# First attention: ten warming products between the query-bias products and the first turning

## Chip, cores and metric

One Trainium2 chip with two dies of four cores each; the program runs on all eight cores. The metric is the device time in microseconds of the slowest core.

## What is computed

Two layers of a Perceiver-like block over x (4 batches of 128 rows, 512 wide) and a context ctx (4 batches of 2048 rows). Layer 0: cross attention, linear attention with a running sum over the sequence, a mixture of 8 experts (2 chosen); layer 1: cross attention with 16 heads, causal attention, a quantized feed-forward part. The edit touches only the first step:

```python
x = x + L0_xattn(ctx, ctx, layernorm(x))
# inside:
q = query @ W1.T + b1
k = key @ W2.T + b2
attn = softmax(q @ k.T / 32)           # over the 2048 context rows
out = (attn @ value) @ W3.T            # value is the context itself
```

## The kernel before

Each core computes the first attention for all four batches (the later linear attention needs them), its own batch last; from there on each core keeps one batch, and the two cores of a batch share the last feed-forward part by halves.

In the first attention, k isn't built. The kernel multiplies q by W2 first, so that scores are products of that with the transposed context, and what b2 contributes is one number per query row, the *query bias*, q times b2. Products with the context are made of three products each of rounded high parts and rest parts (`three`, L615 to L617): ScalarE copies the high part (L1026), VectorE subtracts it for the low part (L1406 for the transposed context, L1424 for its rows).

TensorE runs its own list, in this order:
1. warming products (`keep_clock`), turning of the normalized x, projection of q (L615 to L617), product with W2;
2. `a_scores(0)`: eight half chunks of 256 context rows into banks 0 to 3;
3. `a_query_bias` (L607): four batches by four products, one column wide, for batch 0 into bank 4 and for the others into bank 7;
4. `a_turn(0)` (L667): the exponentials of batch 0 are transposed, in four groups of four; groups 0 and 3 go to bank 5, 1 to bank 6, 2 to bank 7;
5. for each further batch: `a_scores(b)`, `a_mix(b - 1)` (weights times context, L680 to L688), `a_turn(b)`.

The other engines follow by semaphores. VectorE finds the largest scores (L1451), takes the bias (L1455 and L1467) and forms the shift of the exponentials; ScalarE makes these (L1115), and a turning waits for them. ScalarE copies each turned group (L1026), VectorE subtracts it (L1437), and the fourth group of a turning waits for VectorE's work on the first, since both use bank 5. SP's queue loads the context in an order written out by hand, each load once the tile that it overwrites is free.

`keep_clock(i, n)` issues n products of the identity with itself into the first 128 columns of bank i. Nothing reads them. It stands at seven places of the kernel before: twice ahead of the first projection, and at five places in later stages, none of them in the first attention's loop.

Of the kernel before, what the change touches and what calls it, by code (L numbers as in the profile page):

```python
# [50 lines left out]
def build(nc, a, out, stages=LAST):  # L51
    ctx = ExitStack()
    with ctx:
# [33 lines left out]
        def bank(i, n=1):  # L87
            return PS[:, 512 * i:512 * (i + n)]
# [494 lines left out]
        def _(pe):  # L583
# [15 lines left out]
            def keep_clock(i, n):  # L599


                for _ in range(n):
                    pe.matmul(bank(i)[:, 0:P], ident[:, :], ident[:, :], start=True, stop=True)  # L603
# [36 lines left out]
            def a_query_bias(t, dst):  # L640

                return gemm(dst, lambda i: a_qt[:, i, P * t:P * (t + 1)], lambda i: b2c[:, i:i + 1], KC)
# [12 lines left out]
            def a_turn(b):  # L655
                for g in range(4):
                    pe.wait_ge(a_exp, 2 * b + 1 + g // 2)
                    if g == 3:
                        pe.wait_ge(a_pld, 3 * b + 1)
                    elif b == 0 and ATB[g] == 7:  # L660
                        pe.wait_ge(a_qbe, 2)
                    elif b and g == 0:
                        pe.wait_ge(a_phd, 4 * b)
                    elif b:
                        pe.wait_ge(a_pld, 3 * (b - 1) + g + 1)
                    for j in range(4):
                        last = pe.transpose(bank(ATB[g])[:, P * j:P * (j + 1)],  # L667
                                            a_p[:, CH * g + P * j:CH * g + P * (j + 1)], ident[:, :])
                    last.then_inc(a_t, 1)
# [24 lines left out]
            for t in range(1, NB):  # L694
                last = a_query_bias(t, bank(7)[:, t:t + 1])
            last.then_inc(a_qbd, 1)
            a_turn(0)
            for b in range(1, NB):
                a_scores(b)
# [1245 lines left out]
```

## Time and profile before

| | us |
|---|---|
| median of 2 runs | 650.69 |
| the two runs | 639.31 and 662.08 |
| the profiled execution's own time | 638.78 |
| its span on the slowest core (5) | 636.7 |
| spans of the eight cores | 627.5 to 636.7 |

In rows of the profile PE is TensorE's matmul, PEld its weight load, DVE VectorE, ACT ScalarE, POOL GpSimd and SP the engine whose queue issues most loads. L667 is line 667 of the kernel. PS is the accumulator memory of eight banks, AR, RR, ARR and TL are large work tiles. A matmul's time includes its passage through the array, so that neighbours overlap: the pace is the distance from start to start. The clock is a share of full speed: 1.00 is 2.4 GHz, 0.50 is 1.2 GHz.

### The profile page before, as it was taken

The page shows a single profiled execution, that of the slowest core. Times are in us where ns is not written, and L with a number is a line of the kernel's source. Part 1 is how long each engine was busy: PE and PEld are TensorE (multiplying, and loading weights), DVE is VectorE, ACT ScalarE, POOL GpSimd, SP SyncE. Part 2 cuts the span into 40 slices and gives each one's busy share as a digit, 9 for nine tenths or more (in the row PEclk, how much of TensorE's full clock was granted, in tenths as well). Part 3 has the DMA queues.
Part 4 walks back from the last instruction along what each step waited for, and adds up shares of the span by engine and source line. Part 5 has one row for each costly group of instructions (what it writes and reads, how often), then busy time and mean ns, then how long its engine had stood idle before and what let it go on. Part 6 is the DMA issues. An engine that isn't in the chain of part 4 may idle for free.

```text
span 636.7 us, 9976 instructions; the slowest of 8 cores (627.5 to 636.7 us)
## 1 busy us (share of the span) xinstructions
PE 601.6 (94%) x4130; PEld 481.9 (76%) x4130; DVE 443.2 (70%) x561; ACT 338.8 (53%) x449; POOL 18.9 (3%) x50
## 2 busy tenths in 40 slices
PE   6999999999989989999999996999999989899987
PEld 6779979786744667888888886898767668669756
DVE  5467778796547869888888884412699659864755
ACT  2557667664148367777666753674222157543515
POOL 1000000000000000000000000011021100000000
PEclk9897898989999998888888888899999989899998
DMA  6958679967900599999999972675036801419500
GB/s 199 284 190 318 223 287 302 274 240 227 355 13 0 175 320 298 340 335 329 314 319 320 318 260 106 216 253 173 20 110 200 285 2 37 167 39 342 209 0 9
DMA packets 23292, 133.85 MB, mean 210 GB/s; under 512 B 3280, under 2 KB 3536, under 8 KB 11216
## 3 DMA queue, kind: packets, MB, share of 16 engines
q1 hardware_dynamic: 19408, 115.40, 54.8%
q0 software_dynamic: 3840, 17.83, 8.4%
q8 instruction: 33, 0.54, 0.3%
q14 instruction: 11, 0.09, 0.1%
HBM read 129.94 MB, written 3.28 MB: 209 GB/s over the span
## 4 chain that ended last, share of the span: by engine, by line
PE 81%; DVE 11%; ACT 4%; issue 2%; DMA 2%; ACTq 0%; DVEq 0%
PE PS L615 14%; PE PS L617 14%; PE PS L616 13%; PE PS L607 10%; PE PS L818 3%; PE PS L912 2%; PE PS L787 2%; PE PS L789 2%; PE PS L788 2%; PE PS L898 2%; PE PS L688 2%; DVE ARR L1424 1%; PE PS L682 1%; PE PS L680 1%; PE PS L681 1%
## 5 line engine op out<-in xcount | busy, mean ns | idle before, releaser
L615 PE MATMUL PS<-RR 128*128 128x256 f32 (+1 forms) x464 | 165.0, 356 | 6.9 <-DVE RR L1650 4.1
L617 PE MATMUL PS<-RR 128*128 128x256 f32 (+1 forms) x464 | 161.0, 347 | 0.0
L616 PE MATMUL PS<-RR 128*128 128x256 f32 (+1 forms) x464 | 160.9, 347 | 0.0
L615 PEld LDWEIGHTS PS<-RR 128*128 128x128 f32 x464 | 94.6, 204 | 29.2 <-issue 8.9
L617 PEld LDWEIGHTS PS<-RR 128*128 128x128 f32 x464 | 94.5, 204 | 9.2
L616 PEld LDWEIGHTS PS<-RR 128*128 128x128 f32 x464 | 94.6, 204 | 8.6 <-issue 0.3
L1026 ACT ACTIVATE RR<-AR 128x1024 fp32r<-128x1024 f32 (+2 forms) x73 | 84.3, 1183 | 13.1 <-PE PS L617 6.1
L1026 ACT ACTIVATE ARR<-AR 128x1024 fp32r<-128x1024 f32 (+1 forms) x54 | 61.2, 1152 | 12.9 <-PE PS L682 9.1
L1026 ACT ACTIVATE AR<-PS 128x512 f32<-128x512 f32 (+1 forms) x41 | 23.5, 596 | 68.7 <-PE PS L617 65.3
L1706 DVE TENSOR_REDUCE d_mx<-PS 128x4 f32<-128x2048 f32 x15 | 34.3, 2289 | 17.3 <-PE PS L818 17.3
L1406 DVE TENSOR_TENSOR RR<-AR,RR 128x1024 fp32r<-128x1024 f32 x32 | 38.0, 1218 | 1.8 <-ACT RR L1026 1.7
L1596 DVE TENSOR_TENSOR ARR<-AR,ARR 128x1024 fp32r<-128x1024 f32 x32 | 38.9, 1216 | 0.5 <-ACT ARR L1026 0.5
L1214 ACT ACTIVATE Y<-PS 128x256 f32<-128x256 f32 x32 | 12.4, 386 | 45.2 <-PE PS L617 45.2
L607 PE MATMUL PS<-AR,TL 128*128 128x512 f32 x72 | 33.1, 621 | 2.2 <-ACT TL L1026 2.2
L603 PEld LDWEIGHTS PS<-ident 128*128 128x128 f32 x248 | 30.9, 204 | 4.5 <-POOL identb L557 2.3
L603 PE MATMUL PS<-ident 128*128 128x128 f32 x248 | 31.1, 288 | 2.4 <-POOL identb L557 2.4
L1591 DVE TENSOR_TENSOR RR<-AR,RR 128x2048 fp32r<-128x2048 f32 x14 | 32.0, 2284 | 0.0
L787 PE MATMUL PS<-ARR,XR 128*128 128x512 f32 x64 | 30.2, 472 | 0.9 <-DVE ARR L1596 0.9
L1657 DVE TENSOR_TENSOR Y<-Y,PS 128x256 f32<-128x256 f32 x32 | 13.5, 421 | 23.3 <-ACT Y L1214 23.2
L607 PEld LDWEIGHTS PS<-AR,TL 128*128 128x128 f32 x72 | 14.0, 197 | 20.0 <-issue 17.3
L789 PE MATMUL PS<-ARR,XR 128*128 128x512 f32 x64 | 27.2, 426 | 0.0
L788 PE MATMUL PS<-ARR,XR 128*128 128x512 f32 x64 | 27.2, 425 | 0.0
(248 smaller groups left out, 1015.3 us busy)
## 6 DMA issues: line engine op xcount, KB each, us to landing
AR<-in_ctx_t SPq DMA_DIRECT2D x20, 1024.0 KB, 7.3
AR<-in_moe_w SPq DMA_DIRECT2D x20, 1024.0 KB, 8.0
AR<-in_moe_w SPq DMA_DIRECT2D x32, 512.0 KB, 9.5
TL<-in_moe_w SPq DMA_DIRECT2D x12, 1024.0 KB, 7.8
AR<-in_ctx_n SPq DMA_DIRECT2D x11, 1024.0 KB, 9.3
AR<-in_l1a_w SPq DMA_DIRECT2D x3, 2048.0 KB, 12.5
TL<-in_ctx_n SPq DMA_DIRECT2D x5, 1024.0 KB, 7.2
AR<-in_l0a_w SPq DMA_DIRECT2D x4, 1024.0 KB, 16.6
```

The costliest lines, as they stand in the source:

```text
L603: pe.matmul(bank(i)[:, 0:P], ident[:, :], ident[:, :], start=True, stop=True)
L607: last = pe.matmul(dst, lhs(i), rhs(i), start=(i == 0), stop=(i == k - 1))
L615: pe.matmul(dst, lh(i), rh(i), start=(i == 0), stop=False)
L616: pe.matmul(dst, lh(i), rl(i), start=False, stop=False)
L617: last = pe.matmul(dst, ll(i), rh(i), start=False, stop=(i == k - 1))
L787: pe.matmul(dst, c_gh[s][:, k, :], c_3h[s][:, k, :], start=(j == 0 and k == 0), stop=False)
L788: pe.matmul(dst, c_gh[s][:, k, :], c_3l[s][:, k, :], start=False, stop=False)
L789: last = pe.matmul(dst, c_gl[s][:, k, :], c_3h[s][:, k, :], start=False, stop=(j == UE - 1 and k == 1))
L1026: return act.activation(dst, src, ACT.Copy)
L1406: v.tensor_tensor(a_cl[n % NHR], a_ct[n // 2 % NCH][:, n % 2, :, :], a_ch[n % NHR].bitcast(F32), ALU.subtract).then_inc(a_cld, 1)
L1596: v.tensor_tensor(c_3l[u % 2], c_w3[u % N3], c_3h[u % 2].bitcast(F32), ALU.subtract).then_inc(c_3ld, 1)
L1706: v.tensor_reduce(mx, v3(bank(0, 4), 4), AX, ALU.max).then_inc(d_mxd, 1)
```

## The change

Ten products of the identity with itself, into bank 5, after the last query-bias product and ahead of the first turning. Nothing waits for them and they wait for nothing.

```diff
             for t in range(1, NB):
                 last = a_query_bias(t, bank(7)[:, t:t + 1])
             last.then_inc(a_qbd, 1)
+            keep_clock(5, 10)
             a_turn(0)
             for b in range(1, NB):
                 a_scores(b)
```

## Rows read from the trace of the kernel before

**Rows 1.** The slowest core: its span and its mean granted TensorE clock.
```profile
core 5: 636.7 us, clock 0.908
```
**Rows 2.** The page: busy time by engine, and the chain by engine.
```profile
PE 601.6 (94%) x4130; PEld 481.9 (76%) x4130; DVE 443.2 (70%) x561; ACT 338.8 (53%) x449; POOL 18.9 (3%) x50
...
PE 81%; DVE 11%; ACT 4%; issue 2%; DMA 2%; ACTq 0%; DVEq 0%
```
**Rows 3.** Chain that ended last, core 5: start us, us, what.
```profile
55.26 4.56 PE PS L607 x32
59.82 3.62 PE PS L667 x16
63.44 0.21 PE PS L615
...
64.50 0.12 PE PS L617
```
**Rows 4.** Windows, core 5: stretch, length, busy (x count) by engine, clock, DMA share, GB/s.
```profile
55.08:57.54 2.46, 2.46 (x24) 2.46 (x23) 2.14 (x5) 2.44 (x3) 0.00 (x0) 0.96 0.96 380
57.54:59.68 2.14, 2.14 (x12) 2.14 (x12) 2.00 (x2) 2.13 (x4) 0.00 (x0) 0.50 0.77 325
59.68:63.09 3.41, 3.41 (x18) 3.17 (x18) 1.65 (x4) 2.58 (x5) 0.00 (x0) 0.50 0.69 235
63.09:64.36 1.27, 1.27 (x8) 1.27 (x7) 1.27 (x2) 0.63 (x2) 0.00 (x0) 0.50 0.49 206
64.36:66.96 2.60, 2.60 (x24) 2.60 (x23) 1.87 (x3) 1.16 (x2) 0.00 (x0) 1.00 0.02 6
```
**Rows 5.** Timeline of TensorE, core 5, the warming products of the start: start us, us.
```profile
2.35 6.62 PE L603 MATMUL PS<-ident 128*128 128x128 f32 x40 [2.35 <-POOL identb L557]
...
10.57 2.40 PE L603 MATMUL PS<-ident 128*128 128x128 f32 x20
```
**Rows 6.** The same timeline, the first turning and the first score after it.
```profile
59.68 3.75 PE L667 MATMUL PS<-ident,AR 128*128 128x128 f32 x16
63.09 0.56 PE L615 MATMUL PS<-RR 128*128 128x256 f32 x1
```
**Rows 7.** The same timeline, the second turning.
```profile
88.94 1.47 PE L667 MATMUL PS<-ident,AR 128*128 128x128 f32 x12
91.05 0.63 PE L667 MATMUL PS<-ident,AR 128*128 128x128 f32 x4 [0.63 <-DVE ARR L1437]
91.43 0.36 PE L615 MATMUL PS<-RR 128*128 128x256 f32 x1
```
**Rows 8.** The chain again, later in the first attention.
```profile
80.64 0.26 PE PS L680
...
137.62 4.84 DMA AR<-in_ctx_n
...
149.67 0.23 PE PS L680
```
**Rows 9.** Timeline of VectorE, core 5, after the first and the third turning.
```profile
61.51 1.47 DVE L1437 TENSOR_TENSOR ARR<-PS,ARR 128x512 fp32r<-128x512 f32 x2 [1.50 <-ACT ARR L1026]
...
118.21 1.29 DVE L1437 TENSOR_TENSOR ARR<-PS,ARR 128x512 fp32r<-128x512 f32 x2 [3.75 <-ACT ARR L1026]
```
**Rows 10.** Windows of core 6: its first turning, and the scores after it.
```profile
59.12:62.42 3.30, 3.30 (x16) 3.06 (x17) 1.54 (x4) 1.74 (x4) 0.00 (x0) 0.50 0.86 288
62.47:64.47 2.00, 2.00 (x18) 2.00 (x17) 2.00 (x3) 0.90 (x3) 0.00 (x0) 1.00 0.11 45
```
**Rows 11.** Windows of core 7: the stretch at half clock.
```profile
56.45:59.86 3.41, 3.04 (x14) 2.80 (x15) 1.30 (x4) 2.79 (x7) 0.00 (x0) 0.50 0.91 276
```
**Rows 12.** Windows of core 5: longer stretches of the kernel.
```profile
91.43:119.44 28.01, 27.38 (x160) 23.34 (x158) 21.70 (x26) 18.21 (x22) 0.00 (x0) 0.88 0.99 323
...
64.36:257.80 193.44, 185.12 (x889) 140.00 (x889) 144.19 (x198) 113.58 (x134) 0.00 (x0) 0.92 0.69 228
...
257.80:380.00 122.20, 122.20 (x494) 100.95 (x493) 104.52 (x106) 81.00 (x98) 1.22 (x2) 0.82 0.96 317
```

## Prediction

> **What bounds the kernel now.** I read the cores first [rows 1]: all eight run the same program, core 5 is the slowest with a span of 636.7 us inside a profiled execution of 638.78 us, so 2.1 us lie around the span. The page then says what the span is made of [rows 2]: TensorE is busy 94% of it and holds 81% of the chain of work that ended last, VectorE 11%, ScalarE 4%, a DMA 2%. A microsecond put into or taken out of TensorE's queue on that chain is a microsecond of the result, unless another engine had it to spare.
>
> Next I read that chain around the edited line [rows 3]. The 32 query-bias products (L607, one column wide) take 4.56 us, the 16 turnings (L667) 3.62 us, and the first scores of the next batch (L615 to L617) follow at 0.21 us each; from 64.50 us they take 0.12 us. No other engine stands in this piece: TensorE is the bound before, in and after the place where the ten products go. The windows say why the pace changes [rows 4]: the granted clock is 0.96 of full in most of the bias products, and 0.50 (1.2 GHz of 2.4) for the rest of them, all of the turning and the first 1.27 us of the scores. So the one-column products are what TensorE did when the clock fell, and it was back at 1.00 from 64.36 us [rows 4] without any warming: the turnings and a few score products brought it back.
>
> **The change, part by part.** `keep_clock(5, 10)` adds ten products of the identity with itself, waits on nothing and signals nothing. Bank 5 is free (its query projection was taken before the scores) and the first turning overwrites it. Nothing is removed, no wait is added, no DMA issue and nothing on the queues of SP, ScalarE, VectorE or GpSimd moves. Behind the new products on TensorE's queue stand the turning, all later scores, mixings and everything after.
>
> *Price of a product.* The trace shows the helper elsewhere [rows 5]: 28 records for 14 products, so each is two passes, and 20 passes took 2.40 us, 0.12 us each. These stood at full clock. The price at half clock is not shown cleanly: the 40 passes at the start took 6.62 us, 0.166 each, and no clock is recorded for the first of them. The nearest row is the turning itself, same 128x128 form, at 0.50: from 59.68 us to the first score at 63.09 us [rows 6] are 3.41 us for 16, 0.213 us each. I take 0.213 per pass; twice the full-clock price, 0.24, is the upper end, 0.12 (the clock at full throughout) the lower. Twenty passes: 4.26 us, with 2.4 and 4.8 as ends.
>
> *Where the clock stands meanwhile.* On core 5 the products would begin at about 59.68 us, 2.14 us after the fall. Thus they cannot prevent it; at best they restore the clock sooner. In the trace the clock was restored at 64.36 us while TensorE was just as full (3.41 of 3.41 us busy) with turnings [rows 4]. Products of the same size in their place give the chip no more activity than it had, so I leave the time of the return where it is: 20 passes end at 59.68 + 4.26 = 63.94 us, still at half clock.
>
> *What that gives back.* The turning then runs almost wholly at full clock. Its price there is that of the second turning [rows 7]: first transposition at 88.94 us, next score at 91.43 us, 2.49 us, of which 0.63 us is a wait for VectorE's low part of the first group, since the fourth group reuses the first one's bank. Against 3.41 us it saves 0.92 us, not half: ScalarE's copy (0.61 us) and VectorE's subtraction (0.70 us) become what is late. Two of the transpositions would still be at half clock (63.94 to 64.36 us), worth some 0.1 us, which I leave out. The scores that now run between 63.09 and 64.36 us at half clock would run at full: about six products at 0.21 instead of 0.12 us [rows 3] save 0.55 us.
>
> *Sum.* +4.26 - 0.92 - 0.55 = +2.8 us on core 5. With 4.8 for the passes it is +3.3; if nothing is given back, because the clock stays low through the turning also, +4.3 to +4.8.
>
> *Does it reach the end?* Up to the next turning the chain is TensorE's alone. Later turnings hold short waits for the other two engines and from 118 us VectorE leads, with one load of ctx_n (4.84 us) behind it [rows 8]. But those pieces hang by data on TensorE's preceding turning: VectorE had been idle 3.75 us at 118.21 us before it took that [rows 9] and so starts later by as much. The load at 137.62 us is issued when VectorE frees its buffer, so it moves too. VectorE and ScalarE could work ahead during the added 2.8 us only with what is ready; VectorE already idles 1.50 us there, waiting for ScalarE's copy of the first turned group, which comes after the products [rows 9]. No transfer in the chain starts at a time of its own. I count nothing as absorbed.
>
> *Other cores.* Core 6 shows the half clock through 3.30 us of pure turning, then 1.00 [rows 10]; on core 7 it lasts from 56.45 to 59.86 us only [rows 11]. There the same sum is some 16 passes at half clock (3.4 us) and 4 at full (0.5 us), less the same 0.92 us for the turning, near +3. The slowest core is of the first kind, so the sum of core 5 stands.
>
> One rule speaks against my step that turnings restore the clock. The row first: on core 6 TensorE did nothing but transpositions from 59.12 to 62.42 us, at 0.50 throughout, and the scores after 62.47 us stand at 1.00 [rows 10]. The Trainium skill, TensorE: Matmul & The Clock Gate, section Part 4: PE-mode transpose, says that the full clock does not engage for transpose mode, as it isn't counted as PE being busy in the same way. By that rule the clock would come back on account of real products alone, and ten of them ahead of the turning would bring it back earlier. The trace disagrees with the strict reading (number above); a weaker one stays open and is the second case below.
>
> **The rivals.**
> (1) *The forecast*: half clock until about the same moment, +2.8 us, 641.6 us. Its own range is +2.3 to +3.3.
> (2) *The products restore the clock sooner.* For it: core 7 shows the half clock for half as long as core 5 (3.4 against 6.8 us) [rows 4, 11], so an earlier return is possible. Against it: core 5's TensorE was full there already. On core 5 it would come at 57.54 + 3.41 = 60.95 us: six passes at half clock, 14 at 0.12, together 2.97 us, to 62.65; turning 2.49 us to 65.14; before, the scores' start less what they lost is 63.09 + 0.55 = 63.64. Cost +1.5 us, 640.3 us. So even an early return does not pay for the products: twenty passes at full clock cost 2.4 us and the whole half-clock loss behind them is 0.92 + 0.55 = 1.47 us. That is also why I see no way to a gain by this edit.
> (3) *Absorbed.* The later stretch in which VectorE and a load lead has work of its own to spare, and the added time vanishes by 148 us: 638.8 us. For it: the DMA engines are 0.99 busy from 91.43 to 119.44 us [rows 12], so loads land at a pace that isn't TensorE's everywhere. Against it: the chain of [rows 8] starts from a turning each time.
> (4) *The change doesn't do what it says*: the clock remains at half through products and turning and the return is later by their length, nothing given back: +4.3 us, 643.0 us.
> (5) *Slower by over 2%*: the 0.81 level. From 257.8 to 380 us the granted clock is 0.82 with TensorE busy throughout [rows 12]. If ten dense products at this place shift all cores so that 0.81 holds nearly throughout the stretch from 64.36 to 257.80 us, where it averages 0.92 [rows 12] and so is at 1.00 for about 111 us (0.08 lost of the 0.19 between the levels is 0.43 of 193 us at 0.81, the rest at 1.00), each such microsecond costs some 0.13 (0.26 against 0.23 us per wide product [rows 8]). It decides from 77 us on: 10 us plus the 2.8, hence 652 us or more. Two microseconds of small products are a weak lever for that.
>
> **How the numbers follow.** A measurement of this kernel can tell about 2% (13 us) from no change; every likely case lies inside. Chances: forecast 0.54, earlier return 0.16, absorbed 0.16, clock not restored 0.09, the 0.81 level 0.04, a gain over 2% by something I do not see 0.01. The time is the forecast's: 638.78 + 2.8 = 641.6 us, made against the profiled execution, which is next to the lower of the two runs shown (639.31). Their median, 650.69, is the middle of 639.31 and 662.08; a median taken over such a pair would stand at 650.69 + 2.8 = 653.5 us or, by the upper cost, 655. The range reaches from 637 (absorbed, less some 2 us for another execution) to 655 us; of runs like the profiled one alone it would be 637 to 645. By the same cases: faster by over 2% 0.02, within 2% 0.94, slower by over 2% 0.04.
>
> **What would show it.** Right: 20 new records ahead of the first turning, near 4.2 us at 0.50 on core 5, the return of the clock still about 6.8 us after its fall, a turning of about 2.5 us with a wait for VectorE in it, scores at 0.12 us from the start, and the first scores' start some 3.3 us later than before when counted from the end of the bias products. The stretch from those scores to 148 us keeps its length if nothing is absorbed. Wrong: the products at 0.12 us each; no fall of the clock at all; later stages longer or shorter by more than the sum; or 0.81 stretches of another total length, which could hide 3 us in either direction.

## The result, and the profile after

| | before | with the ten products |
|---|---|---|
| median | 639.39 us (24 runs) | 642.61 us (25 runs) |
| the profiled execution, slowest core's span | 636.7 us (core 5) | 641.0 us (core 7) |

The ratio is 1.0048 with a 95% interval of 1.0027 to 1.0069: slower by 3.1 us (1.7 to 4.4), less than 2%, but clear of noise. The longer of the two runs shown ahead of the prediction, 662.08 us, was one of the disturbed executions that comparisons leave out, and so are two of the traces below (after2, early1), of which only the first 90 us are used, from before the disturbance.

The page of the kernel after, its slowest core: span, busy time, the chain by engine. It answers to [rows 2].

```profile
span 641.0 us, 10016 instructions; the slowest of 8 cores (629.5 to 641.0 us)
PE 605.6 (94%) x4150; PEld 487.2 (76%) x4150; DVE 443.1 (69%) x561; ACT 338.6 (53%) x449; POOL 18.9 (3%) x50
PE 82%; DVE 11%; ACT 4%; DMA 2%; issue 1%; ACTq 0%; DVEq 0%
```

TensorE's 40 additional instructions on two rows (ten products of two passes each, so 20 passes and 20 weight loads) are there, and its share of the chain is one point up; VectorE and ScalarE did what they did before.

First core 5, on which the sum was made. The timeline of TensorE there, to be laid beside [rows 6, 7] (lines below the edit are one higher):

```profile
55.70 4.64 PE L607 MATMUL PS<-bcol,AR 128*128 128x1 f32 x32
60.21 4.61 PE L603 MATMUL PS<-ident 128*128 128x128 f32 x20
64.61 1.69 PE L667 MATMUL PS<-ident,AR 128*128 128x128 f32 x12
67.01 0.63 PE L667 MATMUL PS<-ident,AR 128*128 128x128 f32 x4 [0.70 <-DVE ARR L1438]
67.39 0.36 PE L615 MATMUL PS<-RR 128*128 128x256 f32 x1
```

The products take 4.40 us from start to start (4.26 forecast), the turning 2.78 us (2.49) with the forecast wait for VectorE inside. It began at half clock, so it is 0.63 us shorter than before and not 0.92. The scores start at full clock; from the first of them to the second turning are 25.27 us against 25.85. Its windows, as in [rows 4]:

```profile
58.22:60.21 1.99, 1.99 (x12) 1.99 (x11) 1.93 (x2) 1.98 (x4) 0.00 (x0) 0.50 0.64 272
60.21:64.61 4.40, 4.40 (x21) 4.40 (x22) 0.16 (x1) 1.16 (x3) 0.00 (x0) 0.50 0.64 242
...
65.05:67.39 2.34, 1.64 (x15) 1.43 (x15) 1.22 (x3) 1.57 (x3) 0.00 (x0) 1.00 0.00 0
```

Half clock from inside the bias products to 65.05 us, 6.8 us as before. From the start of the bias products to the second turning core 5 took 33.85 us before and 36.96 us now: +3.1 us.

On core 0 the same instructions look like this, the timeline and then the clock over all of it:

```profile
54.83 3.63 PE L607 MATMUL PS<-bcol,AR 128*128 128x1 f32 x32
58.32 2.48 PE L603 MATMUL PS<-ident 128*128 128x128 f32 x20
60.63 1.47 PE L667 MATMUL PS<-ident,AR 128*128 128x128 f32 x12
```
```profile
54.83:63.19 8.36, 7.66 (x70) 7.45 (x69) 5.42 (x10) 7.03 (x10) 0.00 (x0) 1.00 0.81 296
```

The clock never fell. The products took 2.31 us, the bias products 3.49 instead of 3.95, and the sum from them to the second turning is 33.55 us against 33.61 before: nothing lost. So it is on core 1 too; cores 2 and 4 have a half-clock stretch of 3.4 us, the other four one of 6.8 us. Before, all eight cores had the fall, six of them for 6.8 us. On the mean of eight cores the stretch grew from 34.07 to 35.92 us, +1.85 us. What lies behind the second turning took 545.2 us before and 545.3 after (means): nothing of it was absorbed later, and nothing was added.

The slowest core of the execution after, 7, shows the long form (windows; the first is mostly bias products, the second the rest of them, the products and no turning, the third the turning):

```profile
54.77:56.92 2.15, 2.15 (x21) 2.15 (x19) 1.83 (x5) 2.13 (x3) 0.00 (x0) 0.91 0.94 362
56.92:63.74 6.82, 6.82 (x33) 6.82 (x33) 2.47 (x4) 3.00 (x5) 0.00 (x0) 0.50 0.70 265
63.74:66.56 2.82, 2.12 (x21) 1.91 (x19) 1.22 (x3) 1.57 (x3) 0.00 (x0) 1.00 0.00 0
```

### The profile page after: what moved, and what is told of

It is laid out like the page before. It is cut to its first block, busy times and chain, and to the rows that moved or that the text cites. A ratio compares the mean times of both kernels' runs of the same rounds, so it can differ in the third digit from the quotient of the medians.

```text
span 641.0 us, 10016 instructions; the slowest of 8 cores (629.5 to 641.0 us)
## 1 busy us (share of the span) xinstructions
PE 605.6 (94%) x4150; PEld 487.2 (76%) x4150; DVE 443.1 (69%) x561; ACT 338.6 (53%) x449; POOL 18.9 (3%) x50
## 4 chain that ended last, share of the span: by engine, by line
PE 82%; DVE 11%; ACT 4%; DMA 2%; issue 1%; ACTq 0%; DVEq 0%
PE PS L615 14%; PE PS L616 14%; PE PS L617 14%; PE PS L607 10%; PE PS L819 3%; PE PS L913 3%; PE PS L788 2%; PE PS L789 2%; PE PS L790 2%; PE PS L899 2%; PE PS L688 2%; DVE ARR L1425 1%; PE PS L680 1%; PE PS L682 1%; PE PS L681 1%
## 5 line engine op out<-in xcount | busy, mean ns | idle before, releaser
L603 PEld LDWEIGHTS PS<-ident 128*128 128x128 f32 x268 | 35.0, 213 | 4.5 <-POOL identb L557 2.3
L603 PE MATMUL PS<-ident 128*128 128x128 f32 x268 | 35.4, 297 | 2.4 <-POOL identb L557 2.4
## 6 DMA issues: line engine op xcount, KB each, us to landing
AR<-in_l1a_w SPq DMA_DIRECT2D x3, 2048.0 KB, 11.7
```

## The experiments

All ran on other chips of the same kind as the one above. There the kernel before takes 615 to 616 us, and the 0.81 clock level hardly occurs (in before2 the mean clock is 0.972 to 0.986 over the cores, against 0.906 to 0.921 in the first trace). Each label's ratio is to the kernel before on the same chip. The last column but one is read from the traces, one execution each: the time from the start of the last 512-wide product with W2, ahead of the first scores, to the second turning, mean of the eight cores. It takes in everything that an edit here can move up to that point, and its noise from core to core is about 1 us, so that a difference of two such means is uncertain by about 0.5 us; the only trace of the kernel before is before2, for all these chips. The last column is from the timed runs behind the ratio: the mean span of the eight cores, less that of the kernel before on the same chip; it is uncertain by 0.2 to 0.5 us (one standard error).

| label | edit | ratio, 95% interval | cores whose clock fell | us to the second turning | us on the mean core, timed |
|---|---|---|---|---|---|
| before2 | none | | 8 of 8 | 45.33 | |
| after2 | 10 products | 1.0031 (1.0003 to 1.0059) | 6 | 46.96 | +1.9 |
| x5 | 5 products | 1.0015 (0.9991 to 1.0039) | 7 | 45.75 | +1.0 |
| x40 | 40 products | 1.0156 (1.0122 to 1.0190) | 7 | 53.86 | +9.2 |
| turned20 | 20 transpositions | 1.0035 (1.0014 to 1.0056) | 7 | 46.95 | +2.1 |
| spread | 10, among the bias products | 1.0013 (0.9992 to 1.0034) | 0 | 45.22 | +0.9 |
| spread6 | 6, among them | 1.0007 (0.9995 to 1.0020) | 5 | 45.95 | +0.7 |
| spread3 | 3, among them | 0.9997 (0.9980 to 1.0015) | 6 | 45.02 | -0.3 |
| bias1 | a quarter of the bias | 0.9993 (0.9973 to 1.0012) | 8 | 45.04 | +0.3 |
| bias1_x10 | the same, 10 products | none | 0 | 44.14 | none |
| early1 | bias of batch 0 early | 1.0009 (0.9988 to 1.0031) | 8 | 44.99 | +0.6 |
| early2 | two biases early, 10 among the rest | 0.9997 (0.9982 to 1.0013) | 0 | 44.20 | -0.4 |

**How much does a product cost, and is it absorbed?** `keep_clock(5, 40)` in place of 10.

> 40 products in place of 10. Theory (products lie on TensorE's chain at their full length, nothing is absorbed): 30 products more are 60 passes, all after the clock is back, at 0.12 us: 7.2 us on top of the 3.1 us measured for ten, about +10.3 us against the kernel before (ratio 1.016), and from the start of the bias products to the second turning about 43 us on the mean core. Rival (later engines or loads absorb part of the delay): the span behind the second turning, 545.2 us on the mean core before, becomes shorter by several us and the ratio stays under 1.010. Rival (dense products bring the 0.81 clock level on): that span becomes longer by 3 us or more.

Ratio 1.0156: +9.6 us (7.5 to 11.7); in the traces +8.5 us to the second turning, 6.9 of them for the 60 further passes, 0.115 us each. The timeline of core 0:

```profile
50.47 3.63 PE L607 MATMUL PS<-bcol,AR 128*128 128x1 f32 x32
53.96 10.80 PE L603 MATMUL PS<-ident 128*128 128x128 f32 x80
64.60 1.47 PE L667 MATMUL PS<-ident,AR 128*128 128x128 f32 x12
```

Behind the second turning 525.5 us are left against 527.2 in before2 (means), and 526.2 to 527.7 in the other traces that are used to their end. That is far from the 8.5 us that full absorption would show, and the 9.2 us timed on the mean core show nothing absorbed. The theory holds and both rivals fall, the second only for chips without the 0.81 level.

`keep_clock(5, 5)` instead:

> 5 products in place of 10. Theory: ten passes at half clock are 2.1 us; on cores whose clock falls inside the bias products it is back where it was, so the turning is still mostly at half clock and gives little back: +1 to +2 us against before. Rival (it is the return of the clock that pays for the products, and five are enough for it): 0 to -1 us.

+0.4 us in the traces and +0.9 us (-0.6 to +2.4) timed. That is between zero and the theory's +1 to +2, and the interval excludes neither; the mean core's +1.0 us in the timed runs speaks for the lower end of the theory. Where the clock had fallen, five products kept the turning at 3.0 to 3.35 us; on the one core where it hadn't, it took 2.56 us.

**Do transpositions count for the clock?**

```diff
-            keep_clock(5, 10)
+            for _ in range(20):
+                pe.transpose(bank(5)[:, 0:P], ident[:, :], ident[:, :])
```

> The ten products (two passes each) are replaced by 20 transpositions of the identity into the same bank. Theory (transpositions hold or restore the clock like products of the same size): the same as with ten products, ratio 1.005 against before, clock back to 1.00 within 3.4 or 6.9 us after its fall, ahead of the first scores' second microsecond. Rival (the rule that transpositions don't count as activity): the clock stays at 0.50 through all 36 transpositions on every core and comes back only some us into the scores; from the bias products to the second turning about 4 us longer than with ten products.

The same as ten products, 46.95 against 46.96 us. Core 3 has the long fall; its timeline and windows (the first window, at 0.50 to its end, holds the last bias products, the 20 transpositions and the first of the turning; the one before it, from 54.28 us, was at 0.50 too):

```profile
51.98 4.72 PE L607 MATMUL PS<-bcol,AR 128*128 128x1 f32 x32
56.56 4.51 PE L698 MATMUL PS<-ident 128*128 128x128 f32 x20
60.86 1.60 PE L667 MATMUL PS<-ident,AR 128*128 128x128 f32 x12
```
```profile
56.20:61.11 4.91, 4.91 (x25) 4.91 (x25) 0.38 (x2) 2.20 (x4) 0.00 (x0) 0.50 0.71 260
61.11:63.55 2.44, 1.74 (x17) 1.53 (x15) 1.22 (x3) 1.58 (x3) 0.00 (x0) 1.00 0.02 7
```

Since 56.56 us this TensorE did nothing but transpositions, and the clock came back among them. On core 2 it did not fall at all through the bias products, 20 transpositions and the turning:

```profile
50.48:58.75 8.27, 7.57 (x71) 7.36 (x69) 5.43 (x10) 6.66 (x10) 0.00 (x0) 1.00 0.94 303
```

The Trainium skill, TensorE: Matmul & The Clock Gate, section Part 4: PE-mode transpose, says that transpose mode doesn't engage the full clock; in this kernel it restores and holds it as products do. The rival falls.

**Is it the chip's lower level?** Both kernels once more, without the 0.81 level.

> The kernel before, once more, for a trace from the chip of these runs. Theory: half clock from inside the bias products on nearly every core, turning 3.4 us, bias start to second turning shorter than with ten products by about 2.4 us (20 passes at full) to 3.3 us, and the span behind the second turning the same as with 5, 10 or 40 products.

> Ten products in one place, once more. Theory: ratio 1.004 to 1.005 against before, as on the first chip. Rival (the cost came from the 0.81 clock level, which the first chip showed): about 1.000 where that level doesn't occur.

+1.9 us (0.2 to 3.6) timed, +1.63 in the traces. The cost is there without the 0.81 level, so that rival falls. Smaller than the 2.4 to 3.3 us that I expected for the mean core. The kernel before shows in this trace what the sum had passed over, a wait of TensorE ahead of the turning. Core 3, TensorE and then ScalarE:

```profile
50.42 3.64 PE L607 MATMUL PS<-bcol,AR 128*128 128x1 f32 x32
54.31 3.47 PE L667 MATMUL PS<-ident,AR 128*128 128x128 f32 x16 [0.25 <-ACT AR L1115]
```
```profile
51.76 1.28 ACT L1115 ACT_TABLE_LOAD   x1
53.05 1.11 ACT L1115 ACTIVATE AR<-PS,a_bias 128x1024 f32<-128x1024 f32 x1
```

The first exponentials end 3.74 us after the bias products' start at the earliest, and the turning cannot start ahead of them, however fast the bias products are. On cores 5, 6 and 7 of this trace they are later, and TensorE waits 1.5 to 1.7 us. On core 6 ScalarE had itself waited 2.31 us for a load of the context, ahead of a copy that stands before the exponentials in its queue (TensorE, then ScalarE):

```profile
55.99 3.77 PE L667 MATMUL PS<-ident,AR 128*128 128x128 f32 x16 [1.70 <-ACT AR L1115]
```
```profile
51.42 2.00 ACT L1026 ACTIVATE RR<-AR 128x1024 fp32r<-128x1024 f32 x2 [2.31 <-DMA AR<-in_ctx_t]
```

The turning thus starts 3.9 to 5.3 us after the bias products there, 4.57 us on the mean core.

**Does the wait for the exponentials hide products?** Here the query bias uses one of its four products (the other three quarters of the sum over the width are left out, so its value is another), once without and once with the ten products.

```diff
-                return gemm(dst, ..., lambda i: b2c[:, i:i + 1], KC)
+                return gemm(dst, ..., lambda i: b2c[:, i:i + 1], 1)
```

> The kernel before with one product of four in each query bias, so that 8 passes stand in place of 32 (left out: three quarters of the bias sum). Theory (behind the last scores the turning can start no sooner than the first exponentials, which end about 4.1 us after the start of the bias products): the turning starts 3.8 to 4.3 us after the bias products' start, with a wait for the exponentials of 3 us, against 4.57 us before; half clock on most cores, since TensorE idles. Rival (the bias products are the bound): the turning starts under 2 us after them, about 3 us gained.

> The same one product of four, and the ten warming products behind (left out: three quarters of the bias sum). Theory (products cost only what reaches beyond the exponentials): 0.9 us of bias and 2.3 us of products fit into the wait, so the ten products cost nothing: turning at 3.9 to 4.4 us after the bias products' start, clock held on nearly all cores, turning 2.5 us; from there to the second turning 1 to 2 us less than without the products, and ratio to before 0.996 to 0.999. Rival (products cost their length anywhere): 1.6 us or more longer than without them.

bias1: the turning starts 4.30 us after the bias products on the mean core, though these last 0.95 us. bias1_x10: 4.27 us. The start of the turning of core 0 in bias1, and of core 0 in bias1_x10:

```profile
57.92 3.77 PE L667 MATMUL PS<-ident,AR 128*128 128x128 f32 x16 [3.79 <-ACT AR L1115]
```
```profile
54.23 2.48 PE L603 MATMUL PS<-ident 128*128 128x128 f32 x20
58.24 1.75 PE L667 MATMUL PS<-ident,AR 128*128 128x128 f32 x12 [1.53 <-ACT AR L1116]
```

The ten products lie inside the wait, the clock holds on all eight cores, and the way to the second turning is 0.90 us shorter than without them. There they do what warming products are for. In bias1, where TensorE idles 2.9 to 4.0 us in that place, the clock fell on all eight. The theory holds in the traces (1 to 2 us was somewhat too much, and 0.90 is less than twice the uncertainty of such a difference); of bias1_x10 there is no timed ratio, so the gain in time is not shown.

**Can the clock be held in the place that the kernel has?** Products ahead of each of the last three batches' bias products: three each and one behind (spread), two each (spread6), one each (spread3).

```diff
             for t in range(1, NB):
+                keep_clock(5, 3)
                 last = a_query_bias(t, bank(7)[:, t:t + 1])
             last.then_inc(a_qbd, 1)
+            keep_clock(5, 1)
```

> The same ten products, but three ahead of each of the last three batches' bias products and one after them. Theory (the clock falls because one-column products are too thin): with dense products between them the clock doesn't fall on most cores, the bias products cost 3.5 us instead of 4.6, the products 2.4, the turning 2.5 and the scores start at full: bias start to first score 8.4 us against 8.1 before and 10.5 with ten products in one place; about +0.5 us to -1 us against before. Rival (ten products are too few to hold it when mixed with the bias products): half clock as before and 4 to 5 us for the products, ratio 1.005 or more.

The clock held on all eight cores, as the windows of core 1 show from the first bias product to the first score:

```profile
53.73:62.10 8.37, 7.67 (x71) 7.46 (x69) 5.52 (x10) 7.10 (x10) 0.00 (x0) 1.00 0.88 320
```

The same ten products cost 1.7 us less than in one place (45.22 against 46.96 us), and in the traces the second turning comes when it does without them. Timed, they cost 0.8 us (-0.5 to +2.1), and +0.9 us on the mean core, where turned20 on the same chip has +2.1. So they pay for most of themselves or all, and for no more.

> Two products ahead of each of the last three batches' bias products, none after. Theory (dense products between thin ones hold the clock, and each costs its length): clock held on most cores, bias start to turning 3.5 + 12 x 0.12 = 4.9 us, to second turning 1 us shorter than with ten spread products (32.15 us); against before 0 to -1 us. Rival (six are too few): half clock on most cores as before, so bias products 4.6 us and products up to 2.5 us, +1 to +2 us.

> One product ahead of each of the last three batches' bias products. Theory: three products (0.7 us) are too thin to hold the clock: it falls on most cores, +0.5 to +1.3 us against before. Rival (any dense product between them is enough): clock held, bias start to turning 4.2 us or as soon as the exponentials are there, -1 to -1.5 us.

With six the clock fell on five cores, with three on six: my expectation for six, that it would hold on most cores, was wrong. For three the fall was as expected, the cost of +0.5 to +1.3 us was not: it is 0.3 us ahead of the kernel before in the traces, which is within their noise. By the ratio both are within noise of the kernel before. On core 3 of spread3 the clock fell 0.3 us after TensorE had waited for the exponentials, at 58.40 us:

```profile
56.14 0.95 PE L607 MATMUL PS<-bcol,AR 128*128 128x1 f32 x8
58.07 3.56 PE L667 MATMUL PS<-ident,AR 128*128 128x128 f32 x16 [0.98 <-ACT AR L1116]
```

**A version from the parts.** early1 moves the bias of batch 0 ahead of the first scores, where TensorE waits 1.2 us for VectorE; early2, whose edit this is, moves two and puts ten products among and behind the other two.

```diff
-            a_scores(0)
             pe.wait_ge(ab_landed, 16)
             a_query_bias(0, bank(4)[:, 0:1]).then_inc(a_qbd, 1)
-            for t in range(1, NB):
-                last = a_query_bias(t, bank(7)[:, t:t + 1])
-            last.then_inc(a_qbd, 1)
+            a_query_bias(1, bank(7)[:, 1:2])
+            a_scores(0)
+            keep_clock(5, 4)
+            a_query_bias(2, bank(7)[:, 2:3])
+            keep_clock(5, 3)
+            a_query_bias(3, bank(7)[:, 3:4]).then_inc(a_qbd, 1)
+            keep_clock(5, 3)
```

> No warming products; the bias products of batch 0 (8 passes, 0.9 us) stand ahead of the first scores, where TensorE idles 1.2 us waiting for VectorE. Theory: they are free there, 24 passes remain (2.7 us at full clock), the turning starts with the exponentials at 4.1 us instead of 4.57 us after the scores; the clock still falls; 0 to -0.5 us. Rival (thin products ahead of the scores bring the fall there): first scores partly at half clock, +1 us or more.

> The bias products of batches 0 and 1 ahead of the first scores; behind them those of batches 2 and 3 with ten warming products mixed in (four, three and three). Theory (thin products fill the idle ahead of the scores, dense ones the wait for the exponentials, so that the clock holds at little cost): turning 4.1 to 4.3 us after the scores and 2.5 us long on nearly all cores; first scores 0.5 us later; -1 to -1.5 us against before, ratio 0.998. Rival (half clock moves to the first scores): those 1 to 2 us longer and the ratio 1.000 or more.

early1 is 0.3 us shorter to the second turning and 1.0009 in time: no difference that can be told. early2 holds the clock on all eight cores, on core 0 as follows from the first score to the one behind the turning:

```profile
39.40:50.55 11.15, 11.15 (x95) 11.15 (x94) 8.90 (x8) 8.80 (x9) 0.00 (x0) 1.00 0.82 240
50.55:57.54 6.99, 6.27 (x56) 5.90 (x55) 5.67 (x10) 6.11 (x9) 0.00 (x0) 1.00 0.88 264
```

It gets to the second turning 1.13 us earlier than the kernel before, as forecast, and 2.8 us earlier than the one with the ten products. Timed it is 0.9997 (0.9982 to 1.0013): -0.2 us, with -1.1 and +0.8 as ends, and -0.4 us on the mean core, so the forecast ratio of 0.998 did not come. Against the kernel with the change (1.0031, 1.0003 to 1.0059, on another chip) it is better by the traces and by the middle of the intervals, which overlap a little; that it beats the kernel before is not shown.

## Why the prediction was right or wrong

*The base: the step that failed.* 641.6 us in a range of 637 to 655; 642.61 measured. By the sum the change was to cost 2.8 us against the profiled execution; 3.1 us (1.7 to 4.4) came out, within 2%. But the only median shown then was 650.69 us, and laid beside that the figure of 641.6 says faster by 9 us, while the measured change is a loss. So the time was forecast the wrong way against the number it stood beside. The step that failed is the base to which the sum was added, in "How the numbers follow": 638.78 us, the profiled execution's own time. With two runs 22.8 us apart only the difference could be forecast, and the time could be right only if the lower run was the typical one. It was (639.39 over 24 runs), yet the upper end of 655 was drawn from the other.

*Price of a product.* Right: 0.12 us a pass at full clock (0.115 by x40), 0.21 to 0.22 at half (4.40 us for 20 on core 5).

*The return of the clock.* Right on core 5 and on three others, wrong as a statement for every core. "They cannot prevent it" failed on cores 0 and 1, where the clock never fell, and on cores 2 and 4 the half clock was the short one. No fall of the clock at all was one of the prediction's own signs of being wrong. Its premise, that the products would begin 2.14 us after the fall, was core 5's: in the kernel before, the clock of core 4 fell 1.17 us after the turning's start, behind the place of the products (windows from that start):

```profile
55.85:57.02 1.17, 1.17 (x13) 1.16 (x13) 0.37 (x2) 1.17 (x4) 0.00 (x0) 1.00 0.00 0
57.02:60.43 3.41, 2.90 (x15) 2.53 (x13) 3.20 (x5) 1.76 (x4) 0.00 (x0) 0.50 0.95 276
```

So the sum of +2.8 us is that of the long case; the mean core lost 1.85 us (1.63 in after2). This is the mis-sized term: 20 passes were costed at 0.213 us each, 4.26 us, on every core, and took between 2.31 and 4.41 us. Which core gets which case isn't fixed by the code: the same kernel shows 0, 3.4 and 6.8 us of half clock on different cores of one execution.

*What it gives back.* For the turning 0.92 us were forecast; it is 0.85 us where the clock is back in time (2.56 us instead of 3.41), and only 0.63 us on core 5 itself (2.78 us), where part of it was still at half clock. The 0.55 us for the scores came out (25.27 us from the first of them to the second turning on core 5, against 25.85 before).

*The exponentials.* Put at nothing. "No other engine stands in this piece" is true of core 5's chain; on four other cores of the same trace TensorE waited 0.2 to 0.4 us for them ahead of the turning. Before2, bias1 and bias1_x10 show what it does: the turning has a floor 3.7 us or more behind the bias products' start. Products cost nothing below it and their whole length above. At full clock the bias products end at 3.5 us and ten products at 5.8 us. Without them the turning starts at 4.3 us on the mean core of bias1 and at 4.6 in before2, so the larger part of the products lies above, and more of it on a core whose exponentials come early.

*Does it reach the end.* Right: 545.2 and 545.3 us behind the second turning, and x40's 9.6 us. The rival of absorption falls. The one of an earlier return happened on a part of the cores. The one of the clock not restored did not, and the 0.81 level, which was there in the profiled execution, took nothing more: the mean clock of the cores is 0.903 to 0.926 after and 0.906 to 0.921 before, and what lies behind the second turning kept its length.

*The rule on transpositions.* The trace's reading was right and turned20 confirms it.

*Luck, and what stays open.* The sum's 2.8 us and the timed 3.1 us agree in part by luck: the sum is that of the long half clock, on four cores of eight the half clock was short or absent, and the mean core lost 1.85 us. That the timed loss is above the mean core's may be noise, as its interval (1.7 to 4.4) takes in 1.85. It may also be that the metric is the slowest core, and the two slowest of the profiled execution, 7 and 5, lost 4.2 and 3.1 us. The runs of after2 do not bear this second reading out: there the mean core lost 1.9 us and the slowest 2.0. No run isolates it on the first chip.

## What to carry to other kernels

Before adding work to keep a clock, find what ends the wait behind it: here the first exponentials, 3.7 us or later behind the bias products' start. In these runs filler up to that point was free, and filler past it cost its length on every core. What it could give back behind it was at most the 1.5 us that the half clock cost there. Ahead of the fall, dense products among the thin ones did more than the same ones behind them: ten in one place cost 1.6 us to the second turning (1.9 us timed), ten spread out nothing to 1 us.

## What the runs showed of the hardware

The clock level of 0.81, which in the first chip's trace covers long stretches [rows 12], was almost absent on the chips of the experiments: mean clocks of 0.97 to 0.99 and 615 to 616 us instead of 0.91 and 639 us, for the same kernel. And within one execution the same instruction stream met no fall, a fall of 3.4 us, or one of 6.8 us, core by core.
